# Softmax of an attention block: exponentials read from PSUM by ScalarE, one activation a head

## The edit

VectorE still takes the four row maxima of an image. It then multiplies them by minus the scale in one small step, and signals ScalarE. ScalarE reads the scores in PSUM itself: one activation for each of the 16 heads, with the scaled maximum as bias and the row sum accumulated into `ssum`, and its last activation of a bank gives the bank back. VectorE's subtraction (L992) and its row sum (L1036) go, and so do the signals `s_exp` and `s_sum`. The wait for the pass before's lists moves from VectorE to ScalarE.

```diff
-        s_exp = signal("s_exp", 4 * GB)
-        s_sum = signal("s_sum", GB)
+        s_bias = signal("s_bias", GB)
...
                 def softmax_exp(b):
+                    act.wait_ge(s_bias.sem, s_bias.at(g, b + 1))
+                    if b == 1:
+                        act.wait_ge(lists_done.sem, lists_done.at(g, 0))
                     for r in range(4):
-                        await_taken(act, g, ("s", b, r))
-                        p = prob[0:N, b % 2, r, :, :]
-                        s_exp.by(nc.scalar.activation(p, p, ACT.Exp, scale=SCALE))
+                        bank = await_full(act, g, ("s", b, r))
+                        for j in range(QUADS):
+                            last = nc.scalar.activation(prob[0:N, b % 2, r, j, :], ps[0:N, bank, j * N:(j + 1) * N], ACT.Exp,
+                                                        bias=smax[0:N, b % 2, r, j:j + 1], scale=SCALE,
+                                                        accum_out=ssum[0:N, b % 2, r, j:j + 1])
+                        taken[bank].by(last)
...
-                    for r in range(4):
-                        own(s_max, 4 * b + r + 1)
-                        bank = TURN[("s", b, r)][0]
-                        taken[bank].by(nc.vector.tensor_tensor(
-                            prob[0:N, b % 2, r, :, :], ps[0:N, bank, 0:4 * N].rearrange("p (j t) -> p j t", j=4),
-                            smax[0:N, b % 2, r, :].unsqueeze(2).to_broadcast([N, 4, N]), ALU.subtract))
+                    own(s_max, 4 * b + 4)
+                    s_bias.by(nc.vector.tensor_scalar(smax[0:N, b % 2, :, :], smax[0:N, b % 2, :, :], -SCALE, None, ALU.mult))
...
-                    if b == 0:
-                        dve.wait_ge(lists_done.sem, lists_done.at(g, 0))
                     if b + 1 < GB:
                         centre(b + 1)
-                    dve.wait_ge(s_exp.sem, s_exp.at(g, 4 * b + 4))
-                    s_sum.by(nc.vector.tensor_reduce(ssum[0:N, b % 2, :, :], prob[0:N, b % 2, :, :, :], AX.X, ALU.add))
-                    own(s_sum, b + 1)
+                    for r in range(4):
+                        await_taken(dve, g, ("s", b, r))
                     s_rec.by(nc.vector.reciprocal(srec[0:N, b % 2, :, :], ssum[0:N, b % 2, :, :]))
...
                 def turn_probs(b):
                     for r in range(4):
-                        pe.wait_ge(s_exp.sem, s_exp.at(g, 4 * b + r + 1))
+                        await_taken(pe, g, ("s", b, r))
```

## The program it belongs to

```python
dots = jnp.einsum('bhqd,bhkd->bhqk', q, k) * SCALE     # 16 heads, 114 x 114, SCALE = 64 ** -0.5
attn = jax.nn.softmax(dots, axis=-1)
out = jnp.einsum('bhqk,bhkd->bhqd', attn, v)
out = out.transpose(0, 2, 1, 3).reshape(B, N, NUM_HEADS * DIM_HEAD)
return out @ w_out
```

## The kernel as it stood

| | |
|---|---|
| time, median of 3 (range) | 1411.32 us (1410.68 to 1413.8) |
| the profiled execution's span | 1402.0 us |
| TensorE matmuls busy | 1020.0 us (73%) |
| VectorE busy | 837.2 us (60%) |
| ScalarE busy | 358.8 us (26%) |
| GpSimd busy | 336.3 us (24%) |
| chain that ended last | PE 40%, DVE 26%, DMA 10%, issue 9%, ACT 2% |

### One profiled run, no edit

One profiled execution on the slowest core, in us unless ns is written; L12 is line 12 of the kernel. 1 busy time (PEld: TensorE's weight loads), 2 busy tenths in 40 slices (PEclk: granted clock), 3 DMA queues, 4 the chain that ended last, 5 costly groups with the idle time before them and its releaser, 6 DMA issues.

```text
span 1402.0 us, 22410 instructions
## 1 busy us (share of the span) xinstructions
PE 1020.0 (73%) x6562; PEld 787.0 (56%) x6563; DVE 837.2 (60%) x2121; ACT 358.8 (26%) x802; POOL 336.3 (24%) x314
## 2 busy tenths in 40 slices
PE   0566688878887796888788788878878837988400
PEld 0443377467656755865675577567558725666300
DVE  0575585847657674756667485765757445776422
ACT  0461142123113212321331242132123203333100
POOL 0052300520340043014104401420340022444300
PEclk9977899979988997998899799879978958999855
DMA  5801530410140023005102400410230234444444
GB/s 133 188 31 44 147 85 14 102 50 0 31 116 18 14 67 84 0 14 114 37 14 53 98 0 14 107 44 12 51 87 14 61 103 118 132 132 135 162 170 160
DMA packets 89590, 103.62 MB, mean 74 GB/s; under 512 B 36230, under 2 KB 76508, under 8 KB 89276
## 3 DMA queue, kind: packets, MB, share of 16 engines
q1 hardware_dynamic: 70756, 73.19, 20.1%
q0 software_dynamic: 9600, 17.93, 4.2%
q10 hardware_dynamic: 9176, 11.91, 3.0%
HBM read 44.17 MB, written 28.89 MB: 52 GB/s over the span
## 4 chain that ended last, share of the span: by engine, by line
PE 40%; DVE 26%; DMA 10%; issue 9%; ACT 2%; POOL 2%; SPq 1%; DVEq 0%; ACTq 0%; POOLq 0%
PE ps L1451 7%; PE ps L1573 5%; PE ps L1509 4%; DVE rope_space L976 4%; PE ps L1410 4%; PE ps L1431 4%; DMA sums_without_experts<-h 3%; DVE vp_space L992 3%; DMA qk_space<-expert_results 3%; DVE rope_space L975 3%; PE ps L1586 3%; DVE ssum L1036 2%; PE ps L1479 2%; PE ps L1532 2%; PE ps L1420 2%
## 5 line engine op out<-in xcount | busy, mean ns | idle before, releaser
L1381 PE MATMUL ps<-xT,w_parts 128*128 128x456 f16 x768 | 153.4, 363 | 4.5 <-DVE xT L960 2.6
L641 POOL TENSOR_TENSOR ln_small<-ln_small,minus_half 114x4 f32<-114x4 f32 (+1 forms) x32 | 27.5, 860 | 515.6 <-DVE ln_small L1007 448.6
L987 DVE TENSOR_REDUCE smax<-ps 114x4 f32<-114x456 f32 x128 | 72.0, 624 | 98.7 <-DMA sums_without_experts<-h 50.9
L1410 PE MATMUL ps<-qk_space 64*114 64x114 f32 x1024 | 84.6, 335 | 50.4 <-DVE vp_space L992 42.0
L1381 PEld LDWEIGHTS ps<-xT,w_parts 128*128 128x128 f16 x768 | 76.1, 99 | 80.3 <-issue 7.9
L1451 PE MATMUL ps<-w_parts,oT 128*114 128x256 f16 x768 | 100.8, 293 | 25.7 <-DVE oT L1020 25.7
L1410 PEld LDWEIGHTS ps<-qk_space 64*114 64x114 f32 x1024 | 77.8, 243 | 61.0 <-issue 60.4
L1431 PE MATMUL ps<-vp_space,probT_space 114*114 114x64 f32 x1024 | 108.1, 264 | 5.3 <-ACT probT_space L763 5.3
L1451 PEld LDWEIGHTS ps<-w_parts,oT 128*114 128x114 f16 x768 | 93.4, 143 | 29.6 <-DVE oT L1020 29.6
L1431 PEld LDWEIGHTS ps<-vp_space,probT_space 114*114 114x114 f32 x1024 | 105.9, 181 | 7.0 <-ACT probT_space L763 7.0
L763 ACT COPY probT_space<-ps 114x456 f32<-114x456 f32 x128 | 63.4, 540 | 178.9 <-PE ps L1420 178.9
(11 more groups left out here) (189 smaller groups left out, 1768.6 us busy)
## 6 DMA issues: line engine op xcount, KB each, us to landing
qk_space<-rope_space SPq DMA_DIRECT2D x256, 114.0 KB, 2.3
vp_space<-expert_lists SPq DMA_DIRECT2D x72, 144.5 KB, 2.2
sums_without_experts<-h ACTq DMA_DIRECT2D x8, 456.0 KB
qk_space<-expert_results SPq DMA_DIRECT2D x4, 912.0 KB
rope_space<-expert_results SPq DMA_DIRECT2D x4, 912.0 KB
h<-in_txt SPq DMA_DIRECT2D x8, 308.0 KB
vp_space<-sums_without_experts SPq DMA_DIRECT2D x5, 456.0 KB
w_space<-in_L_attn_w_qkv SPq DMA_DIRECT2D x8, 256.0 KB, 4.0
```

Of the source, the lines that this page charges most:

```text
L987: s_max.by(nc.vector.tensor_reduce(smax[0:N, b % 2, r, :], ps[0:N, bank, 0:4 * N].rearrange("p (j t) -> p j t", j=4), AX.X, ALU.max))
L1381: last = nc.tensor.matmul(ps[:, bank, 0:GT], wqk[:, wp, kc, which, half, j * 128:(j + 1) * 128], xT[:, xp, kc, :], start=(kc == 0 and (wp, ...
L1410: last = nc.tensor.matmul(ps[0:N, r, j * N:(j + 1) * N], qkr[rows, 0, 2 * j + r // 2, cols], qkr[rows, 1, 2 * j + r // 2, cols], start=Tru ...
```

## Measured

New time over old: 1.0347, so slower.

The changed kernel took 1461.61 us, median of four runs (1455.91 to 1472.61), beside 1412.11 us for the kernel before (four runs, 1410.68 to 1413.8): a ratio of 1.0347, 95% interval 1.0301 to 1.0393. It is slower by 3.5%, some 49.5 us.

The account below looks back on a forecast made before the run. TensorE's fixed order was taken to set the end, standing still only where VectorE or ScalarE is late; 5.9 us a pass, 47 us in eight, gave 1458 us. Predicted: 1456 us, 8 times in 10 between 1428 and 1495.

Parts of the forecast that it names:

- The mechanism: In the attention, ScalarE alone frees the score banks, with 16 small activations in place of four, so the next scores start later.
- the sum: Over the attention's waits: 5.9 us lost a pass, 47 us in eight passes, giving 1458 us.
- 0.4 us a head, 6.4 us an image: ScalarE's exponentials: estimated cost of one activation of 114 columns with row sum, and of an image, where four took 2.20.
- 4.4 us and 3.0 us lost ahead of the second and third scores: TensorE in each pass: second scores start 4.4 us later, third another 3.0 us later, behind the previous image's exponentials.
- 0.2 us gained ahead of the fourth scores, 1.3 us behind them: Third image's exponentials end at 573.7 against 573.94, 0.2 us gained; for the fourth, the 1.3 us split wait goes.
- The removed row sum was a gain: Ahead of the projection: VectorE's row sum had delayed the split of the heads, and TensorE waited 1.32 us for it.
- The way to the other side: ScalarE's activations at 0.22 us: 3.5 us an image, early losses about 1.6, 2.5 given back, about 1404 us; chance of faster 0.08.

## Review

### Why the prediction held in its time, and where its sum did not

The forecast was 1456 us (1428 to 1495), slower; measured were 1461.61 us. The mechanism was the one that the runs show, but the sum (47 us in all, 1458 us) came near the total with one term too large and another left out. That its 47 us lie so close to the 49.5 measured is in part luck.

**The main cause.** TensorE may start an image's scores only when all four score banks of the image before are given back. The kernel before gave them back with VectorE's subtraction; the changed one with ScalarE's activations, of which the sixteen behind an image's maxima take 5.5 us. With the subtraction back on VectorE, and ScalarE still at sixteen activations with row sums, the kernel took 1388.53 us; with ScalarE giving the banks back after four activations of a bank each (no maximum subtracted, the row sum on VectorE) it took 1385.54 us. So the loss is neither ScalarE's load nor the hand-over from ScalarE, but the time that sixteen small activations hold the banks. Among the three kernels in which ScalarE alone gives the banks back, time follows the hold: with the activations of an image taking 1.88 us (one a bank), 4.05 (sixteen without row sums) and 5.5 (sixteen with them), TensorE waited 54.8, 73.8 and 107.4 us ahead of its scores, and the kernel took 1385.54, 1414.46 and 1461.61 us. In the kernel before that wait was 50.4 us, so the change added 57.0.

**"0.4 us a head, 6.4 us an image": too large.** This estimate of what one small activation costs was taken from activations of 96 columns with scale and bias at 0.33 us, with something added for the row sum. Measured were about 0.34 us a head, 5.5 us an image, with the row sum in it; without it 0.25 us. The read of the accumulator is thus 0.09 us of a small activation's price, and leaving out the row sum alone moved the kernel from 1461.61 to 1414.46 us, from 3.5% over the kernel before to level with it. What the bias from memory costs was not measured by itself. The Trainium skill, page "ScalarE: Activation LUTs", section "What ACT_TABLE_LOAD costs", gives an activation with a bias per partition 280 ns plus 0.833 ns an element, and an overlap of 93 ns back to back. An estimate from that page is 375 ns for 114 columns and 282 ns from one to the next. The trace has 0.36 us for the first of a row of them, which agrees, and 0.25 us from one to the next without the row sum, which is shorter; the measurement decides.

**"4.4 us and 3.0 us lost ahead of the second and third scores": right in place, a little large.** In each pass of four images the scores of the second and the third were to wait for the long holds of the image before. The losses were 3.67 and 2.79 us in one pass compared before and after.

**"0.2 us gained ahead of the fourth scores, 1.3 us behind them": the first missed.** The hold of the third image was to end in time, and a wait of the projection for the split heads to go. Instead 1.28 us were lost ahead of the fourth scores. The hold itself ended hardly later than TensorE was ready (0.34 us of wait); the loss came from the third scores, which took 3.44 us instead of 1.86, at half of the clock, and from the turning behind them, 0.8 us longer, which outweighed the 1.32 us of wait for the split heads that went in this stretch. From there to the last token statistics 3.10 us came back: 1.23 us of a second wait for the split heads, and a last projection that ran at the whole clock in 2.83 us where the compared pass of before had 4.50, at a granted clock of 0.62.

**The step that failed: the sum held TensorE's clock fixed.** 5.9 us a pass, 47 us in eight, were to come from the attention alone, with every matmul as long as before. In the profiled executions the eight attentions grew by 34.4 us, 4.3 a pass, at a granted clock of 0.86 in most of them instead of 0.91 to 0.94, and the seven stages between them, whose work is unchanged, by 24.3 us: their matmuls were busy for 424.80 us instead of 401.35, at a granted clock of 0.80 to 0.81 instead of 0.85 to 0.87. With 56 matmuls of no use a pass put into the waits, the third scores went back to the whole clock (1.86 us) and the kernel took 1440.11 us, 21.5 us less: 1.7% over the kernel before instead of 3.5%. The Trainium skill, page "TensorE: Matmul & The Clock Gate", section "Part 1: The HAM clock gate", says that the array's clock is gated to half or let through whole by how busy the array has lately been; the trace agrees in its two levels, 0.50 and 1.00, and in the third scores, which ran at the lower one behind a wait of 2.08 us. The length of that wait does not decide it alone: without the row sums the third scores took 3.28 us behind a wait of 0.63 us, and with the matmuls of no use 1.86 us behind one of 1.30.

**The removed row sum was a gain, as forecast.** The prediction held VectorE's row sum to delay the split of the heads, for which the projection waits. That wait fell from 25.7 to 6.4 us over the kernel. The gain is worth more than the change leaves to see: with the subtraction kept on VectorE and only the row sum moved, the kernel is 1.9% faster than before (ratio 0.9811, 0.9758 to 0.9864). But the row sum is not the only way to it: with the row sum on VectorE and the subtraction gone, the wait is 6.4 us too.

**The way to the other side, "1404 us if an activation costs only 0.22 us",** did not come about, but was of the right size: at 0.25 us a head, with the row sum left out, the kernel took 1414.46 us, level with the kernel before.

What stays open is how the 49.5 us divide between waits and clock in a median execution. The profile is of the longest one; its first maxima, at 178.05 us, were already 5.75 us later than in the profile of before, on unchanged work. The matmuls in the waits give 21.5 us for the clock, but they too change when it rises and falls. Nor is it shown why the stages between the attentions ran at the lower clock. Longer waits alone do not explain it: with the subtraction back on VectorE TensorE waited less than in the kernel before, and yet these stages took 483.3 us, 9.0 more than the 474.3 of before.

### What to carry to other kernels

Before moving work to an engine with time to spare, ask which buffer it will then hold and who waits for that buffer: ScalarE had 74% of the span free, and still the kernel lost 3.5%, as its new work stood between TensorE and its banks. Sixteen small activations took 5.5 us where four large ones took about 2; count such a split at the pace of the nearest small rows, and let an early cheap reader free the buffer (here the subtraction) where the long one can work from a copy. Where a wait on TensorE grows, look at the granted clock of the work behind it too: here the third scores lost 1.58 us to it behind a wait of 2.08.

### What the runs showed of the hardware

The accumulated row sum is an instruction of its own, a read of the accumulator behind every activation. It shows 0.19 to 0.30 us in the trace but lies mostly beside the activation: it adds 0.09 us to the distance between heads (5.5 us for sixteen with it, 4.05 without).

Within a row of sixteen the shown time of an activation grows from 0.36 to 0.44 us while the distance stays at about 0.33. The mean of 399 ns in the groups is no price; the distance between starts is.

Sixteen activations from SBUF without a bias took 4.6 us with their row sums, 0.9 us less than from PSUM with a bias.
